# A reordered QKV stage, and the order of VectorE's work at the end of an expert tile

**Profiler page.** One profiled execution on the slowest core, in us unless ns is written; L12 is line 12 of the kernel. 1 busy time (PEld: TensorE's weight loads), 2 busy tenths in 40 slices (PEclk: granted clock), 3 DMA queues, 4 the chain that ended last, 5 costly groups with the idle time before them and its releaser, 6 DMA issues. The chain is left out here.

```text
span 1837.8 us, 38389 instructions
## 1 busy us (share of the span) xinstructions
PE 1597.7 (87%) x10427; PEld 1294.1 (70%) x10427; DVE 1445.0 (79%) x3314; ACT 1282.2 (70%) x2419; POOL 895.3 (49%) x652
## 2 busy tenths in 40 slices
PE   5764299999999994666399999999999999699998
PEld 3342299999999993555367777777777777478887
DVE  3776588888888884666299999999999999556665
ACT  2576266666666661555399999999999999464553
POOL 2267300000000004575398999989898899223443
PEclk9776599999999997787699999999999999899999
DMA  2645666667667662787698888888888888201210
GB/s 63 212 149 179 237 208 232 216 214 230 214 219 231 221 205 85 243 268 237 202 293 273 261 273 254 266 259 275 263 270 268 254 261 263 75 15 54 68 35 35
DMA packets 216497, 371.27 MB, mean 202 GB/s; under 512 B 46981, under 2 KB 148294, under 8 KB 199558
## 3 DMA queue, kind: packets, MB, share of 16 engines
q1 hardware_dynamic: 210054, 353.85, 61.0%
q0 software_dynamic: 6400, 16.92, 2.7%
HBM read 301.71 MB, written 68.98 MB: 202 GB/s over the span
## 5 line engine op out<-in xcount | busy, mean ns | idle before, releaser
L1872 ACT ACTIVATE att_probs<-att_negated,att_neg_max 128x512 f32<-128x512 f32 x512 | 372.8, 728 | 27.1 <-DVE att_neg_max L1919 27.1
L1928 DVE TENSOR_TENSOR att_pT_lo<-att_pT_bank,att_pT_hi 128x512 fp32r<-128x512 f32 x512 | 351.4, 686 | 0.4 <-ACT att_pT_hi L1880 0.3
L1414 POOL DMA_INDIRECT qkv_e_row<-scratch_e_rows,kept_row_i x64 | 62.1, 970 | 522.5 <-POOLq L1108 504.9
L1826 PE MATMUL att_pT_bank<-kept_ident,att_probs 128*128 128x128 f32 x2048 | 307.3, 273 | 0.0
L1880 ACT CAST att_pT_hi<-att_pT_bank 128x512 fp32r<-128x512 f32 x512 | 295.9, 578 | 6.4 <-PE att_pT_bank L1826 0.2
L1826 PEld LDWEIGHTS att_pT_bank<-kept_ident,att_probs 128*128 128x128 f32 x2048 | 255.3, 140 | 43.8 <-issue 0.5
L1817 PE MATMUL att_score_bank<-att_qk 128*128 128x512 f32 x512 | 241.2, 472 | 27.4 <-DMA att_qk<-scratch_qk_rows 25.5
L1838 PE MATMUL att_mix_bank<-att_pT_hi,att_v 128*33 128x512 f32 x512 | 222.3, 434 | 1.1 <-ACT att_mixed L1886 1.1
L1838 PE MATMUL att_mix_bank<-att_pT_lo,att_v 128*33 128x512 f32 x512 | 201.8, 394 | 0.0
L1202 PE MATMUL moe_down_bank<-moe_w_hi,moe_hid_hi 128*128 128x256 f32 x624 | 182.4, 292 | 12.4 <-DVE moe_hid_lo L1267 12.4
L1919 DVE CUSTOM_DVE_ANT_0 att_negated<-att_score_bank,attention_ahead_bias 128x512 f32<-128x512 f32 x256 | 175.4, 686 | 6.3 <-PE att_score_bank L1817 1.9
(11 more groups left out here) (354 smaller groups left out, 4152.1 us busy)
## 6 DMA issues: line engine op xcount, KB each, us to landing
attention_ahead_bias<-in_fside_Bx16xSxS_dram SPq DMA_DIRECT2D x64, 1024.0 KB, 5.5
att_bias<-in_fside_Bx16xSxS_dram SPq DMA_DIRECT2D x64, 1024.0 KB, 5.4
moe_w<-in_L_cond_exp_w_dram SPq DMA_DIRECT2D x58, 1024.0 KB, 7.0
att_qk<-scratch_qk_rows SPq DMA_DIRECT2D x384, 64.0 KB, 4.9
moe_ahead_w<-in_L_cond_exp_w_dram SPq DMA_DIRECT2D x20, 1024.0 KB, 5.4
scratch_e_rows<-moe_out SPq DMA_DIRECT2D x39, 256.0 KB, 2.1
scratch_v_rows<-qkv_v_parts SPq DMA_DIRECT2D x8, 1056.0 KB, 12.3
att_v<-scratch_v_rows SPq DMA_DIRECT2D x128, 66.0 KB, 4.4
```

Of the source, the lines that this page charges most:

```text
L1414: eng.indirect_dma_start(e_row[b % 2][j][:, t, :], None, k["e_rows"], bass.IndirectOffsetOnAxis(k["row_i"][:, at:at + 1], 0)).then_inc(e_g ...
L1826: last = eng.transpose(pT_bank[s % 4][:, c * P:(c + 1) * P], probs[s % 4][:, c * P:(c + 1) * P], k["ident"][:])
L1872: eng.activation(probs[s % 4][:], negated[s % 4][:], ACT.Exp, bias=neg_max[s % 4][:], scale=-1.0).then_inc(probs_ready, 1)
L1928: eng.tensor_tensor(pT_lo[j % 2][:, :, cols], pT_bank[s % 4][:].rearrange("p (c q) -> p c q", q=P), pT_hi[j][:, :, cols].bitcast(F32), ALU ...
```

**Old kernel.**

| | before |
|---|---|
| time, median of three | 1839.44 us |
| profiled execution's own time | 1839.59 us |
| its span | 1837.8 us |
| granted TensorE clock, mean over the span | 0.931 |
| busy: PE / DVE / ACT / POOL | 1597.7 / 1445.0 / 1282.2 / 895.3 us |
| low w1 piece on DVE, 128x512, in a tile (L1258) | 0.69 us |
| high and low part of a quarter of the activations on DVE (L1265, L1267) | 0.43 + 0.69 us |
| one gather on POOL (L1414), and the gap before the next | 0.95 to 1.01, 0.30 us |
| root, v's low part, bo added on POOL (L1420, L1431, L1433) | 1.45, 2.24, 2.40 us |
| DVE in one batch: statistics, four q/k low parts, normalise, v bias, x low parts (L1552, L1580, L1564, L1588, L1571) | 1.41, 2.51, 1.42, 1.28, 2 x 0.69 us |

**Task.**

```python
# L1: two experts a token, gates from a softmax over eight
hid = relu(einsum('nd,edf->nef', h_flat, exp_w1) + exp_b1)      # 256 -> 1024
eout = einsum('nef,efd->ned', hid, exp_w2) + exp_b2             # 1024 -> 256
x = x + einsum('ned,ne->nd', eout, combine)
# L2, first part
scale, shift = split(silu(_sin_emb(timestep)) @ W_ada + b_ada, 2)
x = _ln(src) * (1.0 + scale) + shift
q, k, v = x @ Wq + bq, x @ Wk + bk, x @ Wv + bv                 # 16 heads of 16, q / sqrt(16)
ctx = softmax(mask(q @ k.T + attention_bias)) @ v
x = x + (ctx @ Wo + bo)                                         # x goes on as the residual
```

**Modification.** In the expert stage VectorE makes the low parts of the last two w1 pieces of the next tile after the last quarter of the activations instead of around it. In the QKV stage the loops are unrolled and the order of the steps changes on each engine: gathers run three batches ahead instead of two, with a first batch that is mixed tile by tile as its rows arrive; TensorE turns back the batch before after q and k, then transposes the next batch, then computes v; the value bias is added at the end of an iteration; q and k are evicted, split and stored bank by bank, each with its own wait; the high and low parts of the transposed x have two buffers each, v has one. The core of the diff:

```diff
                         eng.tensor_tensor(hid_lo[:, rows, :], hid[:, rows, :], hid_hi[:, rows, :].bitcast(F32),
                                           ALU.subtract).then_inc(hid_split, 1)
-                        if next:
+                        if next and q < Q - 2:
                             w1_piece(n + 1, 1 - h, q)
                     if next:
+                        for q in range(Q - 2, Q):
+                            w1_piece(n + 1, 1 - h, q)
                         xT_and_w2(n + 1, *following(i, h))
...
-        xT_hi, xT_lo = m.sb("xT_hi", [P, DC, S], F32R), m.sb("xT_lo", [P, DC, S], F32R)
+        xT_hi, xT_lo = ([m.sb(f"xT_{part}{h}", [P, DC, S], F32R) for h in two] for part in ("hi", "lo"))
...
+                for b in range(B):
+                    store_qk(b)
+                    if b > 0:
+                        store_x3(b - 1)
+                    if b + 3 < B:
+                        eng.wait_ge(z_ready, b + 2)
+                        load(b + 3)
+                    store_v(b)
+                store_x3(B - 1)
...
-                def body(b, h, next, after):
-                    if after:
-                        gather(b + 2, range(0, TT // 2))
-                    if next:
+                def v_low(b):
+                    eng.wait_ge(v_high, b + 1)
+                    hi, lo, whole = v_views(b % 2)
+                    eng.tensor_tensor(lo, whole, hi.bitcast(F32), ALU.subtract).then_inc(v_split, 1)
+
+                def add_bo(b):
+                    eng.wait_ge(x3_sb, b + 2)
+                    eng.tensor_tensor(x3[b % 2][:], x3[b % 2][:], k["bo"][:].unsqueeze(1).to_broadcast([P, TT, D]), ALU.add
+                                      ).then_inc(x3_ready, 1)
+
+                half = TT // 2
+                gather(0, range(TT))
+                gather(1, range(TT - 1))
+                root(0)
+                gather(1, range(TT - 1, TT))
+                gather(2, range(TT))
+                for b in range(B):
+                    if b + 1 < B:
                         root(b + 1)
-                    if after:
-                        gather(b + 2, range(TT // 2, TT))
-                    eng.wait_ge(v_high, b + 1)
-                    hi, lo, whole = v_views(h)
-                    eng.tensor_tensor(lo, whole, hi.bitcast(F32), ALU.subtract).then_inc(v_split, 1)
-                    eng.wait_ge(x3_sb, b + 2)
-                    eng.tensor_tensor(x3[h][:], x3[h][:], k["bo"][:].unsqueeze(1).to_broadcast([P, TT, D]), ALU.add
-                                      ).then_inc(x3_ready, 1)
-
-                for h in two:
-                    gather(h, range(TT))
-                root(0)
-                for b in range(B):
-                    body(b, b % 2, b + 1 < B, b + 2 < B)
+                    if b + 3 < B:
+                        gather(b + 3, range(half))
+                    if b > 0:
+                        add_bo(b - 1)
+                    if b + 3 < B:
+                        gather(b + 3, range(half, TT))
+                    v_low(b)
+                add_bo(B - 1)
...
-                def body(b, i, h, next, after):
-                    eng.wait_ge(xT_split, DC * (b + 1))
+                def queries_keys(b):
                     for n in range(4):
                         which, cols = n // DC, slice(n % DC * P, (n % DC + 1) * P)
                         eng.wait_ge(qk_sb, 4 * b + n + 1)
                         for c in range(DC):
+                            if n == 0:
+                                eng.wait_ge(xT_split, DC * b + c + 1)
                             for q, (wt, xt) in enumerate(pairs):
-                                last = eng.matmul(qk_bank[n][:], wt[which][:, c, cols], xt[:, c, :],
+                                last = eng.matmul(qk_bank[n][:], wt[which][:, c, cols], xt[b % 2][:, c, :],
                                                   start=(c == 0 and q == 0), stop=(c == DC - 1 and q == 2))
                         last.then_inc(qk_ps, 1)
+
+                def values(b):
                     eng.wait_ge(x3_sb, b + 1)
                     for t in range(TT):
                         rows = slice(t * P, (t + 1) * P)
                         for c in range(DC):
                             for q, (wt, xt) in enumerate(pairs):
-                                last = eng.matmul(row_bank[t // 2][:, t % 2 * D:(t % 2 + 1) * D], xt[:, c, rows], wt[2][:, c, :],
-                                                  start=(c == 0 and q == 0), stop=(c == DC - 1 and q == 2))
+                                last = eng.matmul(row_bank[t // 2][:, t % 2 * D:(t % 2 + 1) * D], xt[b % 2][:, c, rows],
+                                                  wt[2][:, c, :], start=(c == 0 and q == 0), stop=(c == DC - 1 and q == 2))
                     last.then_inc(v_ps, 1)
-                    if next:
-                        transposes(b + 1)
-
+
+                def x_back(b):
                     eng.wait_ge(v_added, b + 1)
                     for t in range(TT):
                         for c in range(DC):
                             at = t % 2 * D + c * P
-                            last = eng.transpose(row_bank[t // 2][:, at:at + P], xT[h][:, c, t * P:(t + 1) * P], k["ident"][:])
+                            last = eng.transpose(row_bank[t // 2][:, at:at + P], xT[b % 2][:, c, t * P:(t + 1) * P], k["ident"][:])
                     last.then_inc(x3_ps, 1)
 
                 eng.sem_inc(qk_sb, 4)
                 eng.sem_inc(x3_sb, 1)
                 transposes(0)
-                each_batch(eng, body)
+                for b in range(B):
+                    queries_keys(b)
+                    if b > 0:
+                        x_back(b - 1)
+                    if b + 1 < B:
+                        transposes(b + 1)
+                    values(b)
+                x_back(B - 1)
...
+                    if b >= 2:
+                        eng.wait_ge(v_ps, b - 1)
...
+                for b in range(B):
+                    queries_keys(b)
+                    if b > 0:
+                        x3_out(b - 1)
+                    if b + 1 < B:
+                        modulate(b + 1)
+                    v_out(b)
+                x3_out(B - 1)
...
+                def mix(b):
+                    step = Chain(eng, dve, 5 if b == 0 else 8 + 2 * TT + 3 * (b - 1) - 2)
+                    h = b % 2
+                    share = lambda j, t: gate[:, j, b * TT + t:b * TT + t + 1]
+                    eng.wait_ge(x_loaded[h], 16 * (b // 2 + 1))
+                    if b > 0:
+                        eng.wait_ge(e_gathered[h], 16 * 2 * TT * ((b - 1) // 2 + 1))
                     for t in range(TT):
+                        if b == 0:
+                            eng.wait_ge(e_first[t], 32)
                         last = eng.scalar_tensor_tensor(x[h][:, t, :], e_row[h][0][:, t, :], share(0, t), x[h][:, t, :],
-                                                 ALU.mult, ALU.add)
+                                                        ALU.mult, ALU.add)
+                        if b == 0 and t < TT - 1:
+                            step(last)
+                            step(eng.scalar_tensor_tensor(x[h][:, t, :], e_row[h][1][:, t, :], share(1, t), x[h][:, t, :],
+                                                          ALU.mult, ALU.add))
+                            eng.bn_stats(stats[:, t, :], x[h][:, t, :])
...
+                def add_bv(b):
+                    if b > 0:
+                        eng.wait_ge(v_split, b)
...
-                mix(0, 0, 0)
-                normalise(0, 0)
-                split_x(0, 0)
-                each_batch(eng, body)
+                mix(0)
+                normalise(0)
+                split_x(0)
+                for b in range(B):
+                    if b + 1 < B:
+                        mix(b + 1)
+                    for n in two:
+                        split_qk(b, n)
+                    if b + 1 < B:
+                        normalise(b + 1)
+                    for n in two:
+                        split_qk(b, DC + n)
+                    if b + 1 < B:
+                        split_x(b + 1)
+                    add_bv(b)
 
 
 def stage_attention(nc, w, k):
```

More of the change, by code:

```diff
@@ L1306, in stage_qkv @@
         xT = [m.sb(f"xT{h}", [P, DC, S]) for h in two]
-        xT_hi, xT_lo = m.sb("xT_hi", [P, DC, S], F32R), m.sb("xT_lo", [P, DC, S], F32R)
+        xT_hi, xT_lo = ([m.sb(f"xT_{part}{h}", [P, DC, S], F32R) for h in two] for part in ("hi", "lo"))
         qk = m.sb("qk", [P, 4, S])
         qk_hi, qk_lo = ([m.sb(f"qk_{part}{h}", [P, 4, S], F32R) for h in two] for part in ("hi", "lo"))
-        v = [m.sb(f"v{h}", [P, TT, D]) for h in two]
+        v = m.sb("v", [P, TT, D])
         v_parts = [m.sb(f"v_parts{h}", [P, H, TT, VW], F32R) for h in two]
@@ L1319, in stage_qkv @@
         x_loaded = [m.sem(f"x_loaded{h}") for h in two]
+        e_first = [m.lasting_sem(f"e_first{t}") for t in range(TT)]
```

(94 more changed lines are left out.)

27 lines of the change are left out of this document (5 added, 22 removed).

**Effect.** New time over old: 0.9859, so faster.

The changed kernel takes 1812.36 us (median of four runs, 1811.18 to 1813.67) against 1838.58 us for the kernel before (four runs, 1836.87 to 1844.32): a ratio of 0.9859, 95% interval 0.983 to 0.9889.

| stretch | before | after | difference |
|---|---|---|---|
| start to the first low part of an expert tile's rows (setup, routing) | 216.5 us | 215.1 us | -1.4 |
| from there to the last expert tile's output | 490.6 | 470.3 | -20.3 |
| from there to attention's first score instruction on VectorE (the QKV stage) | 206.1 | 200.5 | -5.6 |
| from there to the end | 924.7 | 924.9 | +0.2 |

The account below looks back on a forecast made before the run. TensorE was taken to set the expert stage's pace, and a ring of handovers the QKV stage's. 9 us off the experts and 17 off QKV, together 26, gave 1813 us, range 1802 to 1829.

Parts of the forecast that it names:

- The expert term, 9 us: Expert stage: splitting the activations' last quarter before one w1 piece removes the down projection's wait of about 0.3 us; 9 us off.
- One batch further ahead removes the wait for gathered rows: QKV stage: gathering one batch further ahead removes the wait of VectorE's mixing for gathered rows, 29.0 us.
- The first batch comes 2.5 us earlier: QKV stage, its start: the first batch comes 2.5 us earlier.
- A batch takes 17.4 us instead of 20: QKV stage: the period of a batch falls from about 20 us to 17.4 us.
- ring of handovers: QKV stage: no engine is full; handovers between engines set a period of about 20 us a batch.
- the 15 to 16 us from first to last normalising: QKV stage: the time from first to last normalising, 135.6 us before, falls by some 15 to 16 us.
- forecast sum of the ring without hold-ups, 16.3 us: QKV stage: splits, value bias, mixing and statistics, root, normalising and transposes sum to 16.3 us a batch.
- the holding up of VectorE by these adds, set at 1 us a batch: QKV stage: GpSimd's two adds also hold up VectorE; with a new ring of 16.3 us, 17.4 a batch was expected.
- The tail loses 1 to 2 us: QKV stage, its end: the tail gets 1 to 2 us shorter, as the values now follow the turning back.
- The way to a slower kernel: QKV stage: both GpSimd adds hit every batch's mixing and straight-line code stalls engines; 22 us a batch, kernel about 1850; slower 0.03.

**Why the prediction came out right, and which steps missed.**

The total was forecast as 26 us less and measured as 26.2, but two of its terms were wrong by 11 us each, in opposite directions, so that the total came out this close is luck. The main cause of the faster kernel is the expert stage: one VectorE instruction (0.69 us) no longer stands ahead of the last quarter of the activations, TensorE no longer stalls there, and a tile went from 12.47 to 11.95 us. That is 20.3 us over the stage in the traces; with this part alone the kernel took 1822.3 us against 1840.7. The reordered QKV stage alone gave 6.8 us (1833.9).

- *The expert term, 9 us.* The mechanism was right: the wait for the low part of the hidden activations in each down projection went away, and nothing else came in its place, as the w1 pieces moved back were ready in time. The size was not: the 0.3 us of idle time written beside the wait were taken as its price. A matmul is drawn 0.28 us long but starts 0.12 us after the one before, so a stall costs the written idle time plus the 0.16 us of overlap that is lost, plus a restart that is 0.07 us slower: 0.53 us here, against 0.30. The tile's period fell by 0.52. The Trainium skill, "TensorE: Matmul & The Clock Gate", section "Single matmul latency", gives (398 + N) / 2.4 ns for one bf16 matmul at the high clock, an estimate of 272 ns for 256 columns. The trace of this float32 kernel draws 283 ns at a granted clock of 1.00, 4% more, with an end that the profile models; with 120 ns between starts either figure gives about the same overlap.

- *One batch further ahead removes the wait for gathered rows.* Right: 29.0 us of waits became 6.1, all of it in the first two batches. Behind the first batch, 19.1 us became 1.0.

- *The first batch comes 2.5 us earlier.* Right: first normalising 24.9 us after the experts' end before, 22.4 after.

- *A batch takes 17.4 us instead of 20.* This step failed (the batch's period is that of the ring of handovers between the engines), and with it the 15 to 16 us from first to last normalising; it was 4.9. The steady period is 19.6 us. (Seven periods of 17.4 us would be 121.8, which is 13.8 less than 135.6 and not 15 to 16; that is a slip of the sum, and the smaller part of the miss.) The forecast sum of the ring without hold-ups, 16.3 us, was close: with both GpSimd adds left out, the batches that waited for no rows took 15.1 and 16.4 us. What was mis-sized is the holding up of VectorE by these adds, set at 1 us a batch; it measured 4.6. Before, one of them fell into the time in which VectorE waited for gathered rows, and the two together cost 1.2 us in a batch of the middle; with that wait gone, each falls on VectorE's work: the two splits of x take 3.98 instead of 1.38 us of work with 0.65 us of waiting between them, and the second mixing pass 4.27 instead of 1.67. That is about 2.0 and 2.6 us a batch. With the add of bo moved two gathers ahead and the same work everywhere, the splits took 1.18 and 0.69 us, the second mixing pass 1.67 us, and that batch 16.8 us, which shows the cause. The Trainium skill, "SBUF — State Buffer", section "Who interferes with whom", says that a VectorE instruction with two SBUF inputs contends with a GpSimd instruction that reads SBUF, and calls the ports that they share an exclusive lock. The 2.6 us added to a pass beside a 2.26 us add agree with it.

- *The tail loses 1 to 2 us.* Right only as a sum: from the last normalising to attention's start it was 45.6 us before and 47.4 after. The last value bias comes 7.5 us later, partly since the values' matmuls now wait 3.3 us for ScalarE to free their banks; the stores then need 5.7 us less.

- *What the prediction did not see.* Even a faster ring would have given little. With both GpSimd adds left out, first to last normalising fell by 10.0 us, and the stage by only 5.5: the loads of x came 12.5 us late in all, behind the stores in one queue, and attention started 29.5 instead of 23.3 us after the last value bias. Storing the residual twice left the ring as it was and made the stage 9.5 us longer, nearly all of it at the end. Leaving its store out, with the adds out too, shortened the stage by 2.6 us only, so bytes alone don't explain the queue; what sets its pace stays open.

- *The way to a slower kernel* named adds on the mixing in every batch and stalls from straight-line code. One add a batch did land on the mixing and the other on the splits (on the normalising in the last two batches); the period stayed under 20 us, and no new wait for code shows in the waits of the stage.

**What to carry to other kernels.**

Price a stall of a pipelined engine from start to start, against the spacing of its undisturbed instructions, and check it on the number of instructions in a stretch; here the idle time beside the wait and the busy share both came out too small. When a wait is taken away, look at what used to run in it on a neighbour that holds the engine up: the GpSimd add that ran while VectorE waited was free, and beside VectorE's work an add of 2.3 us cost 2.0 to 2.6 us. Before a ring of engines is shortened, look at the queue that carries its stores: if it is behind at the stage's end, what the ring gains can be given back there (3.6 of 6.6 us with the add of bo moved ahead, 6.2 of 10.0 with both GpSimd adds left out).

**What the runs showed of the hardware that was not expected.**

- One-input work is held up too: normalising took 3.40 and 3.41 us beside a GpSimd add of 2.33 us, and 1.39 without. The gathers GpSimd issues (0.95 to 1.2 us each) slowed no VectorE pass: the mixing took 1.66 us while they ran.
- The spread between runs of one kernel shrank with the QKV order: 1832.77 to 1848.03 us before (16 runs) and 1812.37 to 1828.57 with the expert part alone (seven), but 1811.18 to 1813.67 with the whole change (four) and 1831.69 to 1839.53 with the QKV part alone (ten). The numbers of runs are unequal and small. That gathers issued one batch earlier absorb late transfers would explain it; it was not tried.
- A store of q or k took 0.6 us in the sync engine's queue at the least, often 1.2 to 1.9, and 2.9 to 12.1 us right behind the store of v's parts, with the DMA engines' share between 0.68 and 0.90 in stretches of 20 us. The first three loads of x landed 3.8 to 5.8 us after they went out, the later ones 7.6 to 14.0 us.
